# Starting the next pair's first key block one tile earlier, and alternating the two heads on VectorE

## The chip, the cores and the metric

The kernel runs on one core of one Trainium2 chip. The metric is the device time of the whole program in microseconds, median of several runs. The core has five engines that run their own instruction streams in order and meet only through semaphores: TensorE (PE in the profile), VectorE (DVE), ScalarE (ACT), GpSimd (POOL) and SyncE (SP, which only issues DMAs here).

## What is computed

A transformer layer with adaptive layer norm: an attention whose heads are mixed before and after the softmax, then a mixture of eight experts with a shared expert. The change touches only the attention. There are two batch rows of 512 tokens, 16 heads of 16 channels, rank 2 for each cross-head product. Cut to what matters:

```python
def _cross_head_proj(inputs, qw1, qw2, kw1, kw2, qdd, kdd):
    h_q = einsum('bnts,btin->btsi', inputs, qw1)
    out = inputs + einsum('btsi,btin->bnts', h_q, qw2)
    h_k = einsum('bnts,bsin->btsi', inputs, kw1)
    out = out + einsum('btsi,bsin->bnts', h_k, kw2)
    out = out + inputs * qdd[...] + inputs * kdd[...]
    return out
logits = einsum('bnth,bnsh->bnts', q, k)
logits = _cross_head_proj(logits, pre_*)
probs  = softmax(where(causal, logits, min))
probs  = _cross_head_proj(probs, post_*)
o      = einsum('bnts,bnsh->bnth', probs, v)
```

So each head's logits get a sum over two hidden maps weighted per query (HQ) and two weighted per key (HK), and each head's probabilities are added into two hidden maps per query (Hp) and two per key (Hk).

## The kernel before

**Tiling.** For each of the two batch rows `b` a loop of 32 steps runs over 8 pairs of heads `q` and, within a pair, over 4 tiles `t` of 128 queries (`u = 4 * q + t`). By causality tile `t` has `128 * (t + 1)` key columns: 128, 256, 384, 512. The loop is written out, so each engine has one straight list of instructions. "Tile 1" below means all that the engine's list holds for a step with `t = 1`. In each step every engine works on this tile's logits, and also on an older one's transposed probabilities (five steps back, `T_LAG` and `K_LAG`), which belong to key block `s = (t - 1) mod 4` with `128 * (4 - s)` columns: 128, 512, 384, 256 in tiles 0, 1, 2, 3.

**One step on each engine, in list order.**

- ScalarE: `products(u + 1)` (L641, L643: two scaled copies of HQ for each head, `128 * (t + 2)` columns; they seed the next tile's logits), `transposed(u - 5)` (L671: copies the transposed probabilities out of PSUM banks 4 and 5, one for each head), `exponentials(u)` (L662, one for each head, with a short instruction that reads out the row sum), and in tiles 1 and 2 `key_product(q + 1, 0)` and `(q + 1, 1)` (L651, L652: two scaled copies of the first key block of HK, 512 columns, for one head of the next pair). Every eighth step also `own_copied` (L677), behind tile 1 of the pairs 1, 3, 5, 7.
- TensorE: `logits(u)` (L1241 q times k; L1249 adds the first key block KZ; L1253 the other key blocks through the diagonal matrices DG; L1254 the mask), `transposes(u - 5)` (L1265), `values(u - 6)` (L1278).
- VectorE: `sums_inverted(u - 1)` (L916, the reciprocal of the row sums), `logits(u)` (L906, for each head a custom instruction that adds the two halves of the logits and takes the row minimum, and a short one that reads the minimum out), `key_sums(u - 5)` (L939, four instructions: two for each head, adding into Hk), `query_sums(u - 1)` (L927, four instructions, adding into Hp). Every eighth step also `own_outputs` (L948, L949), behind tile 2 of the odd pairs.
- GpSimd: `sum_weights(u - 1)` (L479, L482: from the reciprocals, the weights of `query_sums` and the scaled diagonals of `transposes`), `diagonals(q + 1, t)` in tiles 1 to 3 (L465), and in tiles 2 and 3 `key_sum(q + 1, 0)` and `(q + 1, 1)` (L471), which adds the two halves of a key product into KZ.

**What orders them.** ScalarE's `exponentials` waits, head by head, for VectorE's `logits` (`logit_read`). VectorE's `key_sums` waits, head by head, for ScalarE's `transposed` (`pt_ready`). TensorE's first logits of a pair wait until both KZ of the pair are there (`kz_ready`, at L1249). A sum into Hk or Hp waits for the sum of the other head before it on the same engine (`hk_added`, `hp_added`), since both add into the same place.

## Time and profile before

| | |
|---|---|
| median of 3 runs | 692.74 us (689.31 to 697.89) |
| the profiled execution's own time | 689.83 us |
| its span in the profile | 688.2 us |
| pairs 1 to 6 of batch row 0 | 134.19 to 256.58 us, 122.39 us |
| pairs 1 to 6 of batch row 1 | 386.78 to 508.72 us, 121.94 us |
| mean TensorE clock granted | 0.934 of full speed; 1.00 in both of these stretches |

The 1.6 us between the own time and the span lie around the profiled span. A pair is counted on VectorE from the reciprocal (L916) of its tile 0, which opens VectorE's tile 1, to that of the next pair. The two stretches of pairs 1 to 6 are the steady part of the loop; pair 0 fills the pipeline, pair 7 has no next pair to prepare.

### The profile page before, as it was taken

Reading aid. Unit: us, or ns where it says so; the run is one execution under the profiler, and the core shown is the slowest. Engines: PE = TensorE matmul, PEld = TensorE weight load, DVE = VectorE, ACT = ScalarE, POOL = GpSimd, SP = SyncE. Lnnn points to the kernel's source line nnn. Section 1 sums busy time; section 2 is a strip of 40 time slices with the busy share of each in tenths; the row PEclk is TensorE's granted clock in tenths of the full one; section 3 lists DMA queues with packets and bytes.
Section 4 is the critical chain, followed back from the end, with each engine's and each line's share of the span. In section 5 each row is a group of like instructions: output and inputs, shape, how many; then the busy total and the mean of one; then the engine's idle time right before and its main releaser. Section 6 shows DMA issues by size and latency. Waiting matters only on the chain.

```text
span 688.2 us, 11376 instructions
## 1 busy us (share of the span) xinstructions
PE 585.1 (85%) x3544; PEld 430.8 (63%) x3545; DVE 487.6 (71%) x1272; ACT 378.9 (55%) x946; POOL 196.5 (29%) x307
## 2 busy tenths in 40 slices
PE   3999995899999998777968899999997785999980
PEld 1887754676776776465736677677766464655550
DVE  5454862799999999665833899999999446654333
ACT  2545627788889884211636888888882211223320
POOL 1001313334434343001405334344342002351104
PEclk8999997999999999899996999999998897699995
DMA  8200010000000000000030220000000420022314
GB/s 299 80 2 0 1 32 0 17 17 16 10 9 16 17 1 1 0 1 1 16 104 3 62 62 17 17 17 3 16 1 1 146 85 0 9 100 62 79 47 133
DMA packets 20791, 25.80 MB, mean 37 GB/s; under 512 B 3328, under 2 KB 16640, under 8 KB 20736
## 3 DMA queue, kind: packets, MB, share of 16 engines
q1 hardware_dynamic: 19200, 20.92, 10.0%
q0 software_dynamic: 1536, 4.20, 2.2%
q8 instruction: 28, 0.46, 0.3%
q14 instruction: 27, 0.22, 0.1%
HBM read 14.62 MB, written 6.29 MB: 30 GB/s over the span
## 4 chain that ended last, share of the span: by engine, by line
PE 39%; issue 24%; POOL 19%; DVE 12%; DMA 2%; ACT 2%; SPq 1%; POOLq 0%; DVEq 0%; ACTq 0%
POOL DG L465 6%; POOL big L471 5%; PE bank L1410 4%; PE bank L1323 3%; PE bank L1328 3%; PE bank L1253 3%; PE bank L1212 3%; PE bank L1133 2%; PE bank L1426 2%; PE bank L1201 2%; POOL RD L482 2%; PE bank L1142 2%; DVE late L939 2%; PE bank L1265 2%; DVE early L927 2%
## 5 line engine op out<-in xcount | busy, mean ns | idle before, releaser
L939 DVE SCALAR_TENSOR_TENSOR late<-bank,W,late 128x512 f32<-128x512 f32 (+3 forms) x256 | 129.0, 546 | 16.2 <-ACT big L671 5.2
L1253 PE MATMUL bank<-DG,HK 128*128 128x128 f32 x768 | 105.8, 283 | 0.0
L1253 PEld LDWEIGHTS bank<-DG,HK 128*128 128x128 f32 x768 | 98.0, 200 | 0.0
L1249 PE MATMUL bank<-ident,big 128*128 128x128 f32 x256 | 60.7, 327 | 23.7 <-POOL big L471 23.7
L1249 PEld LDWEIGHTS bank<-ident,big 128*128 128x128 f32 x256 | 40.7, 200 | 54.4 <-POOL big L471 26.3
L641 ACT ACTIVATE bank<-HQ,W 128x128 f32<-128x128 f32 (+3 forms) x128 | 61.8, 513 | 19.1 <-PE bank L1228 19.1
L479 POOL TENSOR_TENSOR w1r<-W,rsum 128x4 f32<-128x4 f32 x64 | 12.9, 202 | 193.2 <-DVE rsum L916 193.2
L927 DVE SCALAR_TENSOR_TENSOR early<-big,w1r,early 128x128 f32<-128x128 f32 (+3 forms) x128 | 65.5, 553 | 1.1
L1241 PE MATMUL bank<-KCg,QCg 32*128 32x128 f32 (+3 forms) x256 | 52.8, 488 | 10.8 <-ACT Y L643 7.8
L465 POOL TENSOR_TENSOR DG<-ident,W 128x512 f32<-128x512 f32 x48 | 49.9, 1043 | 9.3 <-DVE big L850 9.3
L471 POOL TENSOR_TENSOR big<-big,kz_other 128x512 f32<-128x512 f32 x32 | 40.6, 1269 | 35.9 <-ACT kz_other L652 35.9
L671 ACT ACTIVATE PT<-bank 128x512 f32<-128x512 f32 (+1 forms) x64 | 31.1, 488 | 34.7 <-PE bank L1265 34.5
L1241 PEld LDWEIGHTS bank<-KCg,QCg 32*128 32x128 f32 x256 | 19.7, 186 | 36.6 <-issue 36.3
L662 ACT ACTIVATE big<-big,rowmin 128x128 f32<-128x128 f32 (+3 forms) x64 | 35.3, 554 | 8.3 <-DVE rowmin L906 8.1
L450 POOL COPY late<-big 128x256 f32<-128x256 f32 x8 | 4.8, 602 | 121.7 <-issue 62.8
L1057 DVE SCALAR_TENSOR_TENSOR Y<-Y,bank 128x256 f32<-128x256 f32 x24 | 10.1, 420 | 36.6 <-ACT Y L729 36.6
L927 DVE SCALAR_TENSOR_TENSOR early<-X,w1r,early 128x128 f32<-128x128 f32 (+3 forms) x64 | 34.1, 573 | 0.0
L927 DVE SCALAR_TENSOR_TENSOR early<-late,w1r,early 128x128 f32<-128x128 f32 (+3 forms) x64 | 32.5, 549 | 1.1
L734 ACT ACTIVATE hT<-bank 128x256 f32<-128x256 f32 x24 | 9.2, 384 | 42.9 <-PE bank L1417 42.9
L703 ACT ACTIVATE hT<-bank 128x256 f32<-128x256 f32 x8 | 3.1, 384 | 53.3 <-PE bank L1334 53.3
L1410 PE MATMUL bank<-big,O 128*128 x64 | 30.6, 601 | 0.3 <-issue 0.2
L968 DVE TENSOR_TENSOR ou<-bank,W 128x256 f32<-128x256 f32 x16 | 6.1, 420 | 32.2 <-PE bank L1328 32.2
(235 smaller groups left out, 1400.9 us busy)
## 6 DMA issues: line engine op xcount, KB each, us to landing
slots_in<-late SPq DMA_DIRECT2D x1, 2048.0 KB, 12.0
QCg<-QC SPq DMA_DIRECT2D x16, 128.0 KB, 2.2
KCg<-KC SPq DMA_DIRECT2D x16, 128.0 KB, 2.3
big<-in_gate_w SPq DMA_DIRECT2D x8, 256.0 KB, 3.6
big<-in_up_w SPq DMA_DIRECT2D x8, 256.0 KB, 3.7
big<-in_down_w SPq DMA_DIRECT2D x8, 256.0 KB, 4.9
DG<-slots_in POOLq DMA_DIRECT2D x16, 128.0 KB, 2.5
slots_out<-PT SPq DMA_DIRECT2D x16, 128.0 KB, 2.0
```

What stands on the lines that cost most here:

```text
L465: pool.tensor_tensor(DG[:, q % 2, s, :, :, :], bc(bc(ident[:, :], 1, 2), 1, R), bc(w2, 3, P), ALU.mult).then_inc(pair_ready, 1)
L471: pool.tensor_tensor(z, z, kz_other[:, :], ALU.add).then_inc(kz_ready, 1)
L641: act.activation(bank[u % 2 * 2 + j][:, 0:P * (t + 1)], HQ[:, 0, TRI[t]:TRI[t + 1]], ACT.Copy, scale=weight(b * TI + t, 0, 2, 2 * q + j))
L662: act.activation(x, x, ACT.Exp, bias=rowmin[:, t, j:j + 1], scale=-1.0, accum_out=rowsum[:, t, j:j + 1]).then_inc(exp_done, 1)
L671: act.activation(PTS[u % 2][j][:, 0:P * (TI - s)], bank[4 + j][:, 0:P * (TI - s)], ACT.Copy).then_inc(pt_ready, 1)
L927: ins = dve.scalar_tensor_tensor(hp, XH[q % 2][j][:, TRI[t]:TRI[t + 1]], w1r[:, t, r, j:j + 1], hp, ALU.mult, ALU.add)
L939: ins = dve.scalar_tensor_tensor(hk, bank[4 + j][:, 0:P * (TI - s)], weight(b * TI + s, 3, r, 2 * q + j), hk, ALU.mult, ALU.add)
L1212: mm = pe.matmul(bank[HK_BANKS[n]][:, 0:P * (TI - s)], KW[:, r * KT + k, P * s:P * (s + 1)], QT[:, k, P * s:T], start=(k == 0), stop=(k == ...
L1241: pe.matmul(bank[u % 2 * 2 + j][:, 0:P * (t + 1)], QCg[row:row + 32, P * t:P * (t + 1)], KCg[row:row + 32, 0:P * (t + 1)], start=False, st ...
L1249: pe.matmul(bk[:, 0:P], KZ[p][j][:, P * t:P * (t + 1)], ident[:, :], start=False, stop=False, skip_group_check=True)
L1253: pe.matmul(bk[:, s * P:(s + 1) * P], HK[:, r, off:off + P], DG[:, p, s, r, j, :], start=False, stop=False, skip_group_check=True)
L1410: mm = pe.matmul(bank[j % 2][:, :], src[:, c, :], w[:, c, :], start=(c == 0), stop=(c == KT - 1))
```

## The change

Three lists change. No instruction is added or removed on TensorE, ScalarE or GpSimd; VectorE does the same arithmetic, with one more wait a step (`w1r_ready`, now asked for each head).

- ScalarE: the two key products of the next pair move from tiles 1 and 2 to tiles 0 and 1.
- GpSimd: the two key sums move from tiles 2 and 3 to tiles 1 and 2, and stand ahead of the diagonals there.
- VectorE: instead of logits of both heads, key sums of both, query sums of both, the order is logits of head 0, key sums of head 0, logits of head 1, query sums of head 0, key sums of head 1, query sums of head 1.

```diff
@@ GpSimd
                     if u >= 1:
                         sum_weights(u - 1)
+                    if 1 <= t <= 2 and q + 1 < PAIRS:
+                        key_sum(q + 1, t - 1)
                     if t >= 1 and q + 1 < PAIRS:
                         diagonals(q + 1, t)
-                    if t >= 2 and q + 1 < PAIRS:
-                        key_sum(q + 1, t - 2)
@@ ScalarE
                     if u < STEPS:
                         exponentials(u)
-                        if 1 <= t <= 2 and q + 1 < PAIRS:
-                            key_product(q + 1, t - 1)
+                        if t <= 1 and q + 1 < PAIRS:
+                            key_product(q + 1, t)
@@ VectorE (logits, key_sums and query_sums now take the head j and do one head)
                 for u in range(STEPS + O_LAG + 1):
                     if 0 <= u - 1 < STEPS:
                         sums_inverted(u - 1)
-                    if u < STEPS:
-                        logits(u)
-                    if 0 <= u - K_LAG < STEPS:
-                        key_sums(u - K_LAG)
+                    for j in range(2):
+                        if u < STEPS:
+                            logits(u, j)
+                        if j == 1 and 0 <= u - 1 < STEPS:
+                            query_sums(u - 1, 0)
+                        if 0 <= u - K_LAG < STEPS:
+                            key_sums(u - K_LAG, j)
                     if 0 <= u - 1 < STEPS:
-                        query_sums(u - 1)
+                        query_sums(u - 1, 1)
```

VectorE's list in tile 1 of a later pair, before. `bank2` and `bank3` hold the logits of heads 0 and 1, `bank4` and `bank5` their transposed probabilities; `late4` is Hk, `early` is Hp; ISA is the custom instruction of `logits` and its short readout:

```order
L906 ISA big,rowmin<-bank2,hT 128x256 [waits hp_added,logit_mm,pt_mm]
L906 ISA rowmin 128x1
L906 ISA big,rowmin<-bank3,Y 128x256 [waits hp_added,logit_mm,pt_mm]
L906 ISA rowmin 128x1
L939 SCALAR_TENSOR_TENSOR late4<-bank4,W,late4 128x512 [waits hk_added,pt_ready]
L939 SCALAR_TENSOR_TENSOR late4<-bank4,W,late4 128x512
L939 SCALAR_TENSOR_TENSOR late4<-bank5,W,late4 128x512 [waits hk_added,pt_ready]
L939 SCALAR_TENSOR_TENSOR late4<-bank5,W,late4 128x512
L927 SCALAR_TENSOR_TENSOR early<-big,w1r,early 128x128 [waits hp_added,w1r_ready]
L927 SCALAR_TENSOR_TENSOR early<-big,w1r,early 128x128
```

The logits of head 1 come right behind those of head 0. And the same place now:

```order
L905 ISA big,rowmin<-bank2,hT 128x256 [waits hp_added,logit_mm,pt_mm]
L905 ISA rowmin 128x1
L936 SCALAR_TENSOR_TENSOR late4<-bank4,W,late4 128x512 [waits hk_added,pt_ready]
L936 SCALAR_TENSOR_TENSOR late4<-bank4,W,late4 128x512
L905 ISA big,rowmin<-bank3,Y 128x256 [waits hp_added,logit_mm,pt_mm]
L905 ISA rowmin 128x1
L925 SCALAR_TENSOR_TENSOR early<-big,w1r,early 128x128 [waits hp_added,w1r_ready]
L925 SCALAR_TENSOR_TENSOR early<-big,w1r,early 128x128
L936 SCALAR_TENSOR_TENSOR late4<-bank5,W,late4 128x512 [waits hk_added,pt_ready]
```

The logits of head 1 now stand behind the key sums of head 0, which wait for ScalarE's copy (`pt_ready`).

ScalarE's list from the exponentials of tile 0 to the first copy of tile 1, in a later pair, before:

```order
L662 ACTIVATE big,rowsum<-big,rowmin 128x128 [waits logit_read,rsum_ready]
L662 ACTIVATE big,rowsum<-big,rowmin 128x128 [waits logit_read]
L641 ACTIVATE bank0<-HQ,W 128x384 [waits logit_read]
L641 ACTIVATE bank1<-HQ,W 128x384
L643 ACTIVATE X<-HQ,W 128x384 x2
L671 ACTIVATE PT<-bank4 128x512 [waits pt_mm,pv_mm]
```

Four products of 384 columns stand between the second exponential and the copy. Now:

```order
L662 ACTIVATE big,rowsum<-big,rowmin 128x128 [waits logit_read,rsum_ready]
L662 ACTIVATE big,rowsum<-big,rowmin 128x128 [waits logit_read]
L651 ACTIVATE big<-HK,W 128x512 [waits kz_ready,logit_read]
L652 ACTIVATE kz_other<-HK,W 128x512
L641 ACTIVATE bank0<-HQ,W 128x384 [waits logit_read]
L641 ACTIVATE bank1<-HQ,W 128x384
L643 ACTIVATE X<-HQ,W 128x384 x2
L671 ACTIVATE PT<-bank4 128x512 [waits pt_mm,pv_mm]
```

A key product has come in between. GpSimd's list in tiles 1 and 2 of pair 1, where KZ is `big`, before:

```order
L482 TENSOR_TENSOR Y<-ident,rsum 128x256 [waits pt_mm]
L465 TENSOR_TENSOR DG<-ident,W 128x512 [waits logit_read]
L479 TENSOR_TENSOR w1r<-W,rsum 128x4 [waits hp_added,rsum_ready]
L482 TENSOR_TENSOR Y<-ident,rsum 128x256 [waits pt_mm]
L465 TENSOR_TENSOR DG<-ident,W 128x512 [waits logit_read]
L471 TENSOR_TENSOR big<-big,kz_other 128x512 [waits kz_prod]
```

The first key sum (L471) comes in tile 2, behind two diagonals (L465). Now:

```order
L482 TENSOR_TENSOR Y<-ident,rsum 128x256 [waits pt_mm]
L471 TENSOR_TENSOR big<-big,kz_other 128x512 [waits kz_prod]
L465 TENSOR_TENSOR DG<-ident,W 128x512 [waits logit_read]
L479 TENSOR_TENSOR w1r<-W,rsum 128x4 [waits hp_added,rsum_ready]
L482 TENSOR_TENSOR Y<-ident,rsum 128x256 [waits pt_mm]
L471 TENSOR_TENSOR big<-big,kz_other 128x512 [waits kz_prod]
```

Both key sums are ahead of the diagonals of their tile, and the second is done in tile 2 instead of tile 3.

## Rows read from the trace of the kernel before

**Rows 1.** The page's first part: busy time, share, instructions.
```profile
PE 585.1 (85%) x3544; PEld 430.8 (63%) x3545; DVE 487.6 (71%) x1272; ACT 378.9 (55%) x946; POOL 196.5 (29%) x307
```

**Rows 2.** Windows of pairs 1 to 6: us, busy PE, PEld, DVE, ACT, POOL, clock.
```profile
134.19:256.58 122.39, 116.73 (x884) 88.98 (x885) 116.26 (x317) 106.16 (x268) 51.13 (x78) 1.00 0.05 12
386.78:508.72 121.94, 116.64 (x884) 89.01 (x885) 116.45 (x318) 106.02 (x268) 51.15 (x78) 1.00 0.07 19
```

**Rows 3.** Instruction groups of 134.19 to 256.58 us: busy us, mean ns, idle before.
```profile
L1249 PE MATMUL bank<-ident,big 128*128 128x128 f32 x96 | 21.6, 314 | 5.7 <-POOL big L471 5.7
...
L471 POOL TENSOR_TENSOR big<-big,kz_other 128x512 f32<-128x512 f32 x12 | 15.2, 1270 | 0.0
...
L949 DVE TENSOR_TENSOR O<-bank,O 128x256 f32<-128x256 f32 x2 | 0.8, 424 | 0.1
```

**Rows 4.** VectorE's timeline, pair 2 tile 3 to pair 3 tile 2.
```profile
165.96 0.69 DVE L906 CUSTOM_DVE_ANT_0 late<-bank,Y 128x512 f32<-128x512 f32 x1
...
166.57 1.85 DVE L939 SCALAR_TENSOR_TENSOR late<-bank,W,late 128x256 f32<-128x256 f32 x4
168.34 1.14 DVE L927 SCALAR_TENSOR_TENSOR early<-X,w1r,early 128x384 f32<-128x384 f32 x2
...
170.84 0.29 DVE L906 CUSTOM_DVE_ANT_0 big<-bank,X 128x128 f32<-128x128 f32 x1
...
171.06 1.32 DVE L939 SCALAR_TENSOR_TENSOR late<-bank,W,late 128x128 f32<-128x128 f32 x4
172.29 1.40 DVE L927 SCALAR_TENSOR_TENSOR early<-X,w1r,early 128x512 f32<-128x512 f32 x2
173.73 1.41 DVE L927 SCALAR_TENSOR_TENSOR early<-late,w1r,early 128x512 f32<-128x512 f32 x2
175.06 0.16 DVE L916 RECIPROCAL rsum<-rowsum 128x2 f32<-128x2 f32 x1
...
175.47 0.42 DVE L906 CUSTOM_DVE_ANT_0 big<-bank,Y 128x256 f32<-128x256 f32 x1
175.81 0.09 DVE L906 DVE_READ_ACCUMULATOR2_ANT rowmin<- 128x1 f32 x1
175.81 2.92 DVE L939 SCALAR_TENSOR_TENSOR late<-bank,W,late 128x512 f32<-128x512 f32 x4
178.65 1.25 DVE L927 SCALAR_TENSOR_TENSOR early<-big,w1r,early 128x128 f32<-128x128 f32 x4
...
180.35 0.56 DVE L906 CUSTOM_DVE_ANT_0 big<-bank,X 128x384 f32<-128x384 f32 x1
...
181.30 1.14 DVE L939 SCALAR_TENSOR_TENSOR late<-bank,W,late 128x384 f32<-128x384 f32 x2 [0.39 <-ACT big L671]
```

**Rows 5.** ScalarE's timeline, pair 3, tiles 0 to 2.
```profile
171.43 0.39 ACT L662 ACTIVATE big<-big,rowmin 128x128 f32<-128x128 f32 x1
...
171.81 1.07 ACT L641 ACTIVATE bank<-HQ,W 128x384 f32<-128x384 f32 x2
172.82 1.10 ACT L643 ACTIVATE X<-HQ,W 128x384 f32<-128x384 f32 x2
173.88 0.60 ACT L671 ACTIVATE PT<-bank 128x512 f32<-128x512 f32 x1
...
175.65 0.51 ACT L662 ACTIVATE big<-big,rowmin 128x256 f32<-128x256 f32 x1 [0.34 <-DVE rowmin L906]
...
176.15 0.49 ACT L662 ACTIVATE big<-big,rowmin 128x256 f32<-128x256 f32 x1
...
176.65 0.70 ACT L651 ACTIVATE big<-HK,W 128x512 f32<-128x512 f32 x1
...
177.87 0.57 ACT L677 ACTIVATE big<-bank 128x512 f32<-128x512 f32 x1
178.35 1.29 ACT L641 ACTIVATE bank<-HQ,W 128x512 f32<-128x512 f32 x2
...
180.80 0.84 ACT L671 ACTIVATE big<-bank 128x384 f32<-128x384 f32 x2
```

More of the change, by code:

```diff
@@ L895, in _, with logits @@
                 dve.sem_inc(dve_step, 1)
-                def logits(u):
+                def logits(u, j):
                     t, q = at(u)
                     U = b * STEPS + u
-                    for j in range(2):
-                        dve.wait_ge(logit_mm, 2 * U + j + 1)
-                        after(dve, pt_mm, 2 * (U - 2 * TI) + j + 1)
-                        after(dve, hp_added, 2 * (U - 2 * TI) + j + 1)
-                        dve.sem_inc(dve_step, 1)
-                        dve.tensor_tensor_reduce(out=XH[q % 2][j][:, TRI[t]:TRI[t + 1]], in0=bank[u % 2 * 2 + j][:, 0:P * (t + 1)], in1=ZT[u % 2][j][:, 0:P * (t + 1)],
-                                                 scale=1.0, scalar=3e38, op0=ALU.add, op1=ALU.min,
-                                                 accum_out=rowmin[:, t, j:j + 1]).then_inc(logit_read, 1)
+                    dve.wait_ge(logit_mm, 2 * U + j + 1)
+                    after(dve, pt_mm, 2 * (U - 2 * TI) + j + 1)
+                    after(dve, hp_added, 2 * (U - 2 * TI) + j + 1)
+                    dve.sem_inc(dve_step, 1)
+                    dve.tensor_tensor_reduce(out=XH[q % 2][j][:, TRI[t]:TRI[t + 1]], in0=bank[u % 2 * 2 + j][:, 0:P * (t + 1)], in1=ZT[u % 2][j][:, 0:P * (t + 1)],
+                                             scale=1.0, scalar=3e38, op0=ALU.add, op1=ALU.min,
+                                             accum_out=rowmin[:, t, j:j + 1]).then_inc(logit_read, 1)
                 def sums_inverted(u):
@@ L916, in sums_inverted, with query_sums @@
                     dve.reciprocal(rsum[:, t, :], rowsum[:, t, :]).then_inc(rsum_ready, 1)
-                def query_sums(u):
+                def query_sums(u, j):
                     t, q = at(u)
@@ L922, in query_sums, with key_sums @@
                     dve.wait_ge(w1r_ready, U + 1)
[L923 to L930 removed]
+                    after(dve, hp_added, 2 * U + j)
+                    for r in range(R):
+                        hp = Hp[:, r, TRI[t]:TRI[t + 1]]
+                        ins = dve.scalar_tensor_tensor(hp, XH[q % 2][j][:, TRI[t]:TRI[t + 1]], w1r[:, t, r, j:j + 1], hp, ALU.mult, ALU.add)
+                    ins.then_inc(hp_added, 1)
+                def key_sums(u, j):
                     s, q = at(u)
                     U = b * STEPS + u
[L934 to L940 removed]
+                    dve.wait_ge(pt_ready, 2 * U + j + 1)
+                    after(dve, hk_added, 2 * U + j)
+                    for r in range(R):
+                        hk = Hk[:, r, TRK[s]:TRK[s + 1]]
+                        ins = dve.scalar_tensor_tensor(hk, bank[4 + j][:, 0:P * (TI - s)], weight(b * TI + s, 3, r, 2 * q + j), hk, ALU.mult, ALU.add)
+                    ins.then_inc(hk_added, 1)
                 def own_outputs(g):
```

14 lines of the change are left out of this document (removed).

## The prediction

> **What bounds the kernel now.** I read the busy shares first. Over the whole span TensorE is busy 85% and VectorE 71% [rows 1], which says little, because the attention loop is one stage among several. The windows of pairs 1 to 6 say more: in 122.39 us TensorE is busy 116.73, VectorE 116.26 and ScalarE 106.16 [rows 2], so 95%, 95% and 87%. Three engines are nearly full, and no single one carries the loop; one pair takes 122.39 / 6 = 20.40 us, in batch row 1 20.32 us. Then I read who waits. In the six pairs TensorE loses 5.7 us at L1249, waiting for GpSimd's L471 [rows 3]: the next pair's first key block. VectorE loses two kinds of time. At the switch from head 0 to head 1 it waits for its own last result. In [rows 4] the pair of L927 from 172.29 takes 1.44 us until the next begins, the pair behind it, with nothing to wait for, 1.33: 0.12 lost. Four L939 of 512 columns take 178.65 - 175.81 = 2.84 us, four times 0.66 is 2.65: 0.19 lost. And at 181.30 VectorE stood 0.39 us until ScalarE's copy (L671) was there [rows 4].
>
> That last wait shows the mechanism on which I base everything. ScalarE's list is in order: exponentials of a tile, key product, the next products, and only then the copy that VectorE's key sums need. Follow it from 175.65 [rows 5]: two exponentials of 0.50 until 176.65, the key product until 177.87 (1.22), the own copy until 178.35 (0.48), four products of 512 columns until 180.80 (2.45), the first of two copies of 384 (0.84 for both, which overlap by 0.09, so 0.47), and VectorE starts 0.03 later, at 181.30. All of these times add up without a gap. So from the logits of tile 1 on VectorE to its key sums in tile 2 there is a chain of some 5.7 us on ScalarE, and before the change VectorE has just about as much other work to fill it: four key sums and four query sums, which come behind the logits of both heads.
>
> **What the change does, part by part.**
>
> *The key sums on GpSimd and their wait on TensorE.* L471 takes 1.27 us [rows 3] and now comes in tile 2 instead of 3. The wait of TensorE at L1249 should go altogether: 5.7 us a batch row at most, 11.4 in all, if TensorE set the pace. GpSimd is busy 51.13 of 122.39 us [rows 2], so standing ahead of the diagonals costs nothing; if that cover failed, TensorE would wait for a diagonal at most 1.27 us a tile.
>
> *VectorE's own waits.* With the heads alternating, a sum of head 1 finds that of head 0 long done. That takes away 0.19 + 0.12 = 0.31 us a step, 1.24 a pair. The added wait for `w1r_ready` is already met when it comes, and VectorE's queue behind it holds only key sums; between zero and 0.12 us, the size of a wait just shown, I take zero. The Trainium skill, "VectorE: DVE Perf Modes", section "The DRAIN you can't avoid", says that the semaphore costs nothing extra between chained operations, as the next one has to wait for the pipeline in any case. This trace does not agree, by the 0.12 and 0.19 us just read. By that rule the sums below would keep this time, 0.62 us more a pair in tiles 3 and 0, and the total would be some 7 us higher.
>
> *The new round between VectorE and ScalarE.* This is the term that decides. In the new list the logits of head 1 stand behind the key sums of head 0. Those wait for ScalarE's copy; the copy stands behind ScalarE's second exponential of the tile before; and that one waits for the logits of head 1 of the tile before. So there is a closed round from tile to tile, from one end of head 1's logits to the next, and each tile takes at least that long. Before, the logits of head 1 did not wait for the copy, so the chain had two tiles to run in.
>
> Round from tile 0 to tile 1: hand-over to ScalarE 0.10 (the minimum is out at 175.81 - 0.34 + 0.09 = 175.56 for head 0, the exponential starts 175.65), second exponential 0.38 (171.43 to 171.81), key product 1.22, new here, products of 384 columns 2.02 (twice the 1.01 between 171.81 and 172.82), first copy of 512 0.60 [rows 5]; hand-over to VectorE 0.03, two key sums of 512 1.32, logits of head 1 0.34 + 0.09 (175.47 to 175.81, and the readout) [rows 4]. Sum 6.10 us. VectorE's own work from end to end of the same stretch: query sums of 512 2 x 1.32, key sums of 128 behind them 2 x 0.26 (1.23 for four, less the 0.19), reciprocal 0.08 (0.16 less the overlap of 0.08), logits 0.33 and 0.34 (head 0's are about 0.01 shorter throughout), key sums of 512 1.32 [rows 4], sum 5.24. The round binds, by 0.86. Without the key product it would be 4.88 and would not.
>
> Round from tile 1 to tile 2: 0.10, exponential 0.50, key product 1.22, products of 512 2.45, copy 0.47 [rows 5], 0.03, key sums of 384 1.14 - 0.08 = 1.06, logits 0.56 - 0.08 + 0.09 = 0.57 [rows 4]: 6.40 us, and in odd pairs 0.48 for the own copy, 6.88. VectorE's own: query sums of 128 four times 0.26, key sums of 512 1.32, 0.08, logits 0.46 and 0.48, key sums of 384 1.06: 4.46. The round binds by 1.94, in odd pairs 2.42.
>
> Tile 2 to 3: VectorE's own work is 2 x 0.79 for query sums of 256, key sums of 384 1.06, 0.08, logits 0.60 and 0.61, key sums of 256 0.79 (1.77 for four from 166.57 to 168.34, less 0.19, halved) [rows 4]: 4.72. ScalarE's round there, estimated along the widths (products 0.43 less for each 128 columns less, from 2.45 and 2.02; exponential 0.12 more; copy 0.13 less), is 0.10 + 0.62 + 1.16 + 0.34 + 0.03 + 0.79 + 0.70 = 3.7. VectorE binds. In odd pairs the own outputs add two instructions of 0.42 [rows 3], 0.80 with the wait between them: 5.52. Tile 3 to 0: 2 x 1.06 (L927 of 384, 1.14 less 0.08), 0.79, 0.08, 0.20, 0.22 (170.84 to 171.06), 0.52: 3.93 [rows 4], and VectorE binds.
>
> *The sum.* An even pair takes 6.10 + 6.40 + 4.72 + 3.93 = 21.15 us, an odd one 6.10 + 6.88 + 5.52 + 3.93 = 22.43. Three of each are 130.7 us, against 122.39 and 121.94 [rows 2]: + 8.3 and + 8.8, together + 17.1. The gains of the two parts above are already inside, since VectorE's own work is counted without its waits and TensorE, with 116.7 / 6 = 19.5 us of busy time a pair, never sets the end. Pair 0 has no key sums on VectorE until its end, and pair 7 has no key product: VectorE saves its waits there and loses something similar in tile 1, so I put both at zero, within 2 us either way. The profiled execution's 689.83 becomes 706.9; the median of the runs shown, 692.74, would become 709.8. I take **708 us** between them, 2.5% slower.
>
> **The rivals.**
>
> *The change works as its two savings suggest.* If the round did not close, because ScalarE got ahead of VectorE, TensorE would set the pace: it loses its 5.7 us in each batch row and runs at its busy time. The time would be 689.8 - 11.4 = 678 us. For it speaks that TensorE is busy 95%, and ScalarE idle 13% [rows 2]. Against it, ScalarE cannot get ahead: its exponential of head 1 needs VectorE's logits of the same tile. The Trainium skill, "Perfetto Trace Analysis", section "Identifying the Most-Contended Engine", would have one find the bottleneck by occupancy and optimize that engine first; by it ScalarE's waits would be free, and this rival's time the result. The row at 181.30, where a 95% busy engine waits for an 87% busy one, speaks against it.
>
> *Only one of the two rounds binds.* The key product of tile 0 may find more slack than I count, if VectorE's tile 0 is longer than its 5.24. Then a pair is 0.86 shorter, 12 pairs are 10.3 us, and the time is 697 to 698 us, within 2% of before. It decides as soon as ScalarE's round in tile 0 is below 5.24. Against it: each part of the 6.10 is a duration from a row.
>
> *The clock falls.* TensorE would then idle some 2.3 us a pair instead of 0.9. In these windows the granted clock was 1.00 [rows 2], over the whole span 0.934. If each of 12 pairs lost a further 1.5 us to stretches at half clock (1.2 instead of 2.4 GHz), the time would be 708 + 18 = 726. It decides only where TensorE is late for ScalarE's copy, with over 3 us of slack in most tiles.
>
> *The change doesn't take TensorE's wait away.* The key sum could be as late as before, if GpSimd waited for ScalarE's product. That costs nothing here, as the round above doesn't run through TensorE: the same 708.
>
> **How the numbers follow.** The forecast, with and without that last case, has 0.65; the first rival 0.12, the single round 0.17, the clock 0.06. 8 in 10 is held by **698 to 722 us**: from the single round to the upper price of VectorE's waits and half of the clock's. A measurement of this kernel tells about 2% from no change, so below 679 is faster and above 707 slower. Some of the forecast lies inside 2%, as its sum is only 0.5% above that bound: faster 0.10, same 0.28, slower 0.62.
>
> **What the changed profile would show.** Pairs of about 21.2 and 22.4 us in turn on VectorE. Its wait for L671 ahead of the key sums: some 0.9 us in tile 1, 1.9 to 2.4 in tile 2, none in tiles 3 and 0. ScalarE's second exponential (head 1) waiting for the logits, where before only the first did. No wait of TensorE for L471 in the pairs; instead, waits for ScalarE's products (L643). No 0.19 and 0.12 at the switch of heads. The prediction is wrong if the first key sums of tiles 1 and 2 start without a wait, or if pairs take under 20.4 us.

## The result and the profile after

The changed kernel takes **713.48 us** (median of four runs, 710.93 to 716.64), the kernel before, run in turn with it on the same chip, 691.18 us (689.31 to 697.89). The ratio, taken over all these runs, is **1.0307**, with a 95% interval of 1.0223 to 1.0391. The change costs 3.1%. The prediction was 708 us in a range of 698 to 722, with slower by over 2% as the likeliest case.

The profiled execution took 710.93 us, its span is 709.3 us (688.2 before), its mean granted TensorE clock 0.921 (0.934 before). The busy time of the changed kernel as a whole, which answers to [rows 1]:

```profile
PE 598.9 (84%) x3544; PEld 440.8 (62%) x3545; DVE 479.5 (68%) x1272; ACT 381.4 (54%) x946; POOL 197.8 (28%) x307
```

Nothing is to be seen there but lower shares of a longer span. The windows say where the time is (stretch, its us, then busy us of PE, PEld, DVE, ACT and POOL, the granted clock, DMA share, GB/s). The first two rows are pairs 1 to 6 of the two batch rows and answer to [rows 2]; then come pair 4 (even) and pair 3 (odd) of batch row 0, pair 2 of it, and the stretch at the lower clock where its pair 1 ends and pair 2 begins:

```profile
135.13:268.79 133.66, 122.75 (x886) 93.36 (x884) 113.14 (x317) 106.18 (x267) 51.14 (x78) 0.97 0.05 11
397.59:530.15 132.56, 122.46 (x884) 93.75 (x883) 113.01 (x318) 106.41 (x267) 51.13 (x78) 0.97 0.07 17
...
203.53:225.03 21.50, 19.48 (x146) 14.67 (x144) 18.68 (x53) 17.38 (x45) 8.52 (x13) 1.00 0.06 13
181.29:203.53 22.24, 20.07 (x150) 15.09 (x148) 19.35 (x56) 17.98 (x46) 8.52 (x13) 1.00 0.06 13
157.78:181.29 23.51, 22.33 (x164) 17.61 (x162) 18.53 (x54) 17.61 (x45) 8.52 (x13) 0.95 0.05 12
...
153.40:160.20 6.80, 6.80 (x32) 5.47 (x29) 4.87 (x17) 4.40 (x12) 2.95 (x6) 0.50 0.01 2
```

Against [rows 2] the six pairs are 133.66 - 122.39 = 11.3 us and 132.56 - 121.94 = 10.6 us longer. Together that is 21.9 us, and the span grew by 21.1: all of the loss lies in the steady part of the loop, and the rest gave 0.8 us back. VectorE and ScalarE do the same work as before (113.1 and 106.2 us busy; VectorE's 116.26 of before fell to what the finer waits below show too, 112.9, so a wait for its own last result was partly counted as busy). TensorE's busy time rose from 116.73 to 122.75 us with the same work, as its clock was at 0.97 on average. So the extra time is waiting, and some of it a slower TensorE.

Who waits, by groups of 135.13 to 268.79 us (busy us, mean ns, then the idle time before them and its releaser), answering to [rows 3]:

```profile
L936 DVE SCALAR_TENSOR_TENSOR late<-bank,W,late 128x512 f32<-128x512 f32 x24 | 16.9, 743 | 7.4 <-ACT PT L671 7.4
L936 DVE SCALAR_TENSOR_TENSOR late<-bank,W,late 128x384 f32<-128x384 f32 x24 | 13.7, 613 | 11.2 <-ACT big L671 11.2
L936 DVE SCALAR_TENSOR_TENSOR late<-bank,W,late 128x256 f32<-128x256 f32 x24 | 10.5, 479 | 1.9 <-ACT PT L671 1.9
...
L1249 PE MATMUL bank<-ident,big 128*128 128x128 f32 x96 | 22.2, 321 | 0.0
```

VectorE's key sums (L936, formerly L939) wait 7.4 us in tile 1, 11.2 in tile 2 and 1.9 in tile 3, all for ScalarE's copy (L671). The 5.7 us that TensorE lost at L1249 are gone. Two of TensorE's waits took their place, neither of which the kernel before has in its pairs 1 to 6; the list of waits of the same stretch (us in total, times, longest) has them:

```profile
PE bank L1265 <- DVE late L936: 7.6, 6, 1.4
...
PE bank L1241 <- ACT Y L643: 1.9, 5, 0.5
```

TensorE's timeline has two of the first kind, ahead of pair 2 and of pair 5:

```profile
152.69 0.49 PE L1265 MATMUL bank<-RD,late 128*128 128x128 f32 x2 [1.18 <-DVE late L936]
...
219.96 0.49 PE L1265 MATMUL bank<-qkw_s,big 128*128 128x128 f32 x2 [1.18 <-DVE late L936]
```

The transposes write into the PSUM banks of the two heads, and must wait until the key sums have read them. With the heads in turn, two query sums stand ahead of the key sums of head 1 in a step, so its bank comes free later.

The closed round can be followed link by link. VectorE's timeline from tile 0 of pair 3 to tile 0 of pair 5 (start, duration) shows the logits of head 1, L905 on the second bank, and three of the key sums that waited; its first part answers to [rows 4]:

```profile
177.91 0.28 DVE L905 CUSTOM_DVE_ANT_0 big<-bank,X 128x128 f32<-128x128 f32 x1
...
182.50 1.41 DVE L936 SCALAR_TENSOR_TENSOR late<-bank,W,late 128x512 f32<-128x512 f32 x2 [0.72 <-ACT PT L671]
183.82 0.41 DVE L905 CUSTOM_DVE_ANT_0 big<-bank,Y 128x256 f32<-128x256 f32 x1
...
189.44 1.14 DVE L936 SCALAR_TENSOR_TENSOR late<-bank,W,late 128x384 f32<-128x384 f32 x2 [2.13 <-ACT big L671]
190.50 0.55 DVE L905 CUSTOM_DVE_ANT_0 big<-bank,X 128x384 f32<-128x384 f32 x1
...
195.86 0.68 DVE L905 CUSTOM_DVE_ANT_0 big<-bank,Y 128x512 f32<-128x512 f32 x1
...
200.16 0.28 DVE L905 CUSTOM_DVE_ANT_0 late<-bank,X 128x128 f32<-128x128 f32 x1
...
206.07 0.41 DVE L905 CUSTOM_DVE_ANT_0 late<-bank,Y 128x256 f32<-128x256 f32 x1
...
212.27 0.55 DVE L905 CUSTOM_DVE_ANT_0 late<-bank,X 128x384 f32<-128x384 f32 x1
...
216.57 0.88 DVE L936 SCALAR_TENSOR_TENSOR late<-bank,W,late 128x256 f32<-128x256 f32 x2 [0.45 <-ACT PT L671]
217.36 0.68 DVE L905 CUSTOM_DVE_ANT_0 late<-bank,Y 128x512 f32<-128x512 f32 x1
...
221.66 0.29 DVE L905 CUSTOM_DVE_ANT_0 big<-bank,X 128x128 f32<-128x128 f32 x1
```

And ScalarE's timeline of pair 3 between these logits, answering to [rows 5], with one row of pair 2's tile 1 ahead and one of pair 4's tile 3 behind:

```profile
160.28 0.60 ACT L671 ACTIVATE PT<-bank 128x512 f32<-128x512 f32 x1 [1.80 <-PE bank L1265]
...
184.28 0.51 ACT L662 ACTIVATE big<-big,rowmin 128x256 f32<-128x256 f32 x1 [0.84 <-DVE rowmin L905]
184.79 0.71 ACT L651 ACTIVATE big<-HK,W 128x512 f32<-128x512 f32 x1
...
186.01 0.57 ACT L677 ACTIVATE big<-bank 128x512 f32<-128x512 f32 x1
186.49 1.29 ACT L641 ACTIVATE bank<-HQ,W 128x512 f32<-128x512 f32 x2
...
188.94 0.84 ACT L671 ACTIVATE big<-bank 128x384 f32<-128x384 f32 x2
...
216.16 0.77 ACT L671 ACTIVATE PT<-bank 128x256 f32<-128x256 f32 x2 [1.42 <-PE bank L1265]
```

VectorE's logits of head 1 at 183.82 release ScalarE's second exponential at 184.28 (it had waited 0.84). Behind that follow without a gap the key product, the own copy, the products and, at 188.94, the copy; 0.50 later VectorE's key sums begin, and behind them the logits of head 1 at 190.50. In tiles 1 and 2 each engine waits for the other once.

### The profile page after: what moved, and what is told of

Its sections match the earlier page's. It is cut to its first block, busy times and chain, and to the rows that moved or that the text cites. A ratio compares the mean times of both kernels' runs of the same rounds, so it can differ in the third digit from the quotient of the medians.

```text
span 709.3 us, 11440 instructions
## 1 busy us (share of the span) xinstructions
PE 598.9 (84%) x3544; PEld 440.8 (62%) x3545; DVE 479.5 (68%) x1272; ACT 381.4 (54%) x946; POOL 197.8 (28%) x307
## 4 chain that ended last, share of the span: by engine, by line
PE 55%; DVE 16%; ACT 12%; issue 9%; POOL 3%; DMA 2%; SPq 1%; DVEq 0%; POOLq 0%; ACTq 0%
PE bank L1253 10%; PE bank L1265 5%; DVE late L936 4%; PE bank L1241 4%; PE bank L1410 4%; PE bank L1249 4%; DVE early L925 3%; PE bank L1323 3%; ACT bank L641 3%; PE bank L1328 2%; PE bank L1212 2%; PE bank L1133 2%; PE bank L1201 2%; PE bank L1426 2%; PE bank L1190 2%
## 5 line engine op out<-in xcount | busy, mean ns | idle before, releaser
L936 DVE SCALAR_TENSOR_TENSOR late<-bank,W,late 128x512 f32<-128x512 f32 (+3 forms) x256 | 128.8, 546 | 46.0 <-ACT big L671 25.6
L1253 PE MATMUL bank<-DG,HK 128*128 128x128 f32 x768 | 108.5, 287 | 0.0
L1253 PEld LDWEIGHTS bank<-DG,HK 128*128 128x128 f32 x768 | 100.3, 203 | 0.0
L1249 PE MATMUL bank<-ident,big 128*128 128x128 f32 x256 | 63.1, 338 | 12.7 <-POOL big L471 12.7
L1249 PEld LDWEIGHTS bank<-ident,big 128*128 128x128 f32 x256 | 42.3, 208 | 43.7 <-issue 20.5
L671 ACT ACTIVATE PT<-bank 128x512 f32<-128x512 f32 (+1 forms) x64 | 30.4, 486 | 42.1 <-PE bank L1265 42.0
L465 POOL TENSOR_TENSOR DG<-ident,W 128x512 f32<-128x512 f32 x48 | 49.9, 1043 | 8.1 <-DVE big L850 8.1
L471 POOL TENSOR_TENSOR big<-big,kz_other 128x512 f32<-128x512 f32 x32 | 40.6, 1269 | 36.4 <-ACT kz_other L652 36.4
L1265 PE MATMUL bank<-RD,late 128*128 128x128 f32 x160 | 24.6, 285 | 12.0 <-DVE late L936 12.0
L1265 PE MATMUL bank<-qkw_s,big 128*128 128x128 f32 x128 | 27.1, 295 | 7.9 <-DVE late L936 7.9
## 6 DMA issues: line engine op xcount, KB each, us to landing
slots_in<-late SPq DMA_DIRECT2D x1, 2048.0 KB, 11.9
```

Source lines behind the costliest of these rows:

```text
L465: pool.tensor_tensor(DG[:, q % 2, s, :, :, :], bc(bc(ident[:, :], 1, 2), 1, R), bc(w2, 3, P), ALU.mult).then_inc(pair_ready, 1)
L471: pool.tensor_tensor(z, z, kz_other[:, :], ALU.add).then_inc(kz_ready, 1)
L671: act.activation(PTS[u % 2][j][:, 0:P * (TI - s)], bank[4 + j][:, 0:P * (TI - s)], ACT.Copy).then_inc(pt_ready, 1)
L936: ins = dve.scalar_tensor_tensor(hk, bank[4 + j][:, 0:P * (TI - s)], weight(b * TI + s, 3, r, 2 * q + j), hk, ALU.mult, ALU.add)
L1249: pe.matmul(bk[:, 0:P], KZ[p][j][:, P * t:P * (t + 1)], ident[:, :], start=False, stop=False, skip_group_check=True)
L1253: pe.matmul(bk[:, s * P:(s + 1) * P], HK[:, r, off:off + P], DG[:, p, s, r, j, :], start=False, stop=False, skip_group_check=True)
```

## The experiments

Each ratio is against the kernel before, run in turn with the experiment on the same chip. To compare kernels inside the loop I take the length of an even and an odd pair at full TensorE clock, from VectorE's reciprocal of tile 0 to the next pair's; the kernel before has 19.82 and 20.81 us, the changed one 21.50 and 22.24.

### The two halves of the change apart

**Only the keys earlier** (VectorE's order as before):

```diff
@@ kernel before, ScalarE
-                        if 1 <= t <= 2 and q + 1 < PAIRS:
-                            key_product(q + 1, t - 1)
+                        if t <= 1 and q + 1 < PAIRS:
+                            key_product(q + 1, t)
@@ GpSimd
+                    if 1 <= t <= 2 and q + 1 < PAIRS:
+                        key_sum(q + 1, t - 1)
                     if t >= 1 and q + 1 < PAIRS:
                         diagonals(q + 1, t)
-                    if t >= 2 and q + 1 < PAIRS:
-                        key_sum(q + 1, t - 2)
```

> The key products and key sums one tile earlier, VectorE's order as before. Theory (a closed round, made by the key sums of head 0 standing ahead of the logits of head 1): no round closes here, so no slowdown; TensorE's wait for L471 goes, VectorE keeps its 0.31 us a step: pairs of 20.0 to 20.3 us, ratio to before 0.985 to 1.00. Rival (the longer list of ScalarE in tile 0 alone is the cause): most of the 22 us stay, ratio 1.015 to 1.03.

Measured: 701.74 us, ratio **1.0117** (1.0081 to 1.0153). This was a miss: the move alone makes the kernel slower, though TensorE's wait for L471 is gone from the pairs. Pairs take 20.38 and 21.57 us. VectorE's timeline of pair 4, tile 2, and ScalarE's of the same place:

```profile
204.82 2.39 DVE L939 SCALAR_TENSOR_TENSOR late<-bank,W,late 128x384 f32<-128x384 f32 x4 [0.67 <-ACT big L671]
```

```profile
200.63 0.72 ACT L651 ACTIVATE big<-HK,W 128x512 f32<-128x512 f32 x1 [0.65 <-POOL big L471]
...
204.31 0.84 ACT L671 ACTIVATE big<-bank 128x384 f32<-128x384 f32 x2
```

In the kernel before an even pair had next to no such wait and an odd one 0.39 [rows 4]; here it is 0.67 and 1.15. By the trace two chains lead to it. One runs over GpSimd: both heads' key products use one scratch tile (`kz_other`), so the second product waits until GpSimd has added the first, and GpSimd starts that only when VectorE's reciprocal of the same step is out. ScalarE waited 0.30 us there in four of the six pairs, 0.65 in one. (The kernel before has this wait too, 0.30 to 0.79 us, but at the product in tile 2, behind the copy of that tile.) The other is ScalarE's list itself. It now holds a key product in tile 0 as well, 1.22 us, and runs without a wait from the exponentials of tile 0 over those of tile 1 to that point. Taking GpSimd's wait away would give back only the 0.30 in most pairs.

**Only the alternation** (the keys as before, the changed kernel with the diff above reversed):

> VectorE's new order alone, key products in tiles 1 and 2 and key sums in tiles 2 and 3 as before. Theory: the round of tile 1 to 2 still closes over key product and products (stall of 1.7 us in even and 2.2 us in odd pairs ahead of the key sums of 384), that of tile 0 to 1 doesn't (5.24 of own work against 4.88); tile 2 to 3 gets the second key product (about 5.0 against 4.72). Pairs of 20.6 to 21.3 us, ratio 1.005 to 1.02. Rival (the move is the cause): ratio 0.98 to 1.00, pairs of 19.2 to 20.3 us.

Measured: 725.98 us, ratio **1.0473** (1.0398 to 1.0548). The mechanism is as expected, the size is not. Windows of a pair at full clock, of pair 4, and of the stretch ahead of it:

```profile
157.10:178.23 21.13, 19.28 (x146) 14.57 (x144) 18.87 (x54) 17.62 (x44) 8.51 (x13) 1.00 0.06 14
200.62:224.47 23.85, 22.36 (x146) 16.84 (x145) 18.90 (x53) 17.73 (x44) 8.52 (x13) 0.86 0.05 12
197.60:202.60 5.00, 5.00 (x24) 4.29 (x21) 3.50 (x9) 2.48 (x6) 1.75 (x3) 0.50 0.00 0
```

The pairs at full clock are 21.12 and 22.39 us, as the closed round has it. But nine of the twelve lose a further 1.9 to 2.7 us in tile 1. Pair 4's timelines of TensorE and VectorE:

```profile
193.80 0.49 PE L1249 MATMUL bank<-ident,big 128*128 128x128 f32 x2 [1.74 <-POOL big L471]
...
195.53 0.58 PE L1265 MATMUL bank<-RD,late 128*128 128x128 f32 x2 [0.58 <-DVE late L936]
```

```profile
203.74 1.41 DVE L936 SCALAR_TENSOR_TENSOR late<-bank,W,late 128x512 f32<-128x512 f32 x2 [2.64 <-ACT PT L671]
```

TensorE waits 1.74 us for the key sum and 0.58 for the bank; then its clock is granted at 0.50, the lower of its two levels (1.2 instead of 2.4 GHz), its transposes are late, and the copy and the key sums behind them too. In the changed kernel only a wait of the second kind is left, and less time goes to the lower clock. So the halves are not additive: the move costs 1.2% alone, the alternation 4.7%, both 3.1%. Given the alternation, the move saves 1.6%, and all of it in the stretches at the lower clock: at full clock an even and an odd pair together take 43.51 us with the alternation alone and 43.74 with both.

### The place at which the round closes

**Only the sums alternate**: the logits of both heads come first again, then the sums of head 0 and of head 1. ScalarE's second exponential no longer depends on the key sums.

```diff
@@ changed kernel, VectorE
+                    if u < STEPS:
+                        for j in range(2):
+                            logits(u, j)
                     for j in range(2):
-                        if u < STEPS:
-                            logits(u, j)
-                        if j == 1 and 0 <= u - 1 < STEPS:
-                            query_sums(u - 1, 0)
                         if 0 <= u - K_LAG < STEPS:
                             key_sums(u - K_LAG, j)
-                    if 0 <= u - 1 < STEPS:
-                        query_sums(u - 1, 1)
+                        if 0 <= u - 1 < STEPS:
+                            query_sums(u - 1, j)
```

> The changed kernel with one difference: the logits of both heads come first on VectorE, and only the sums alternate (key sums of head 0, query sums of head 0, key sums of head 1, query sums of head 1). Theory: no round closes, the 0.31 us a step are saved and TensorE's wait for L471 is gone; pairs of 19.2 to 19.7 us, ratio 0.975 to 0.985 (674 to 681 us on the scale of 691). Rival (any order with the early key product is held up by ScalarE): pairs above 20.4 us, ratio above 1.00.

Measured: 694.91 us, ratio **1.0044** (1.0017 to 1.0071). The stalls went as expected. The groups of pairs 1 to 6 answer to those of the changed kernel above:

```profile
L936 DVE SCALAR_TENSOR_TENSOR late<-bank,W,late 128x512 f32<-128x512 f32 x24 | 16.8, 741 | 1.1 <-ACT PT L671 0.6
L936 DVE SCALAR_TENSOR_TENSOR late<-bank,W,late 128x384 f32<-128x384 f32 x24 | 13.6, 607 | 1.5 <-ACT big L671 1.5
```

From 7.4 to 1.1 and from 11.2 to 1.5 us: it is the place of head 1's logits that closes the round, since nothing else differs. But the time came out above the expected range, as pairs take 20.35 and 21.01 us. VectorE's timeline and GpSimd's, pair 2, tile 1:

```profile
156.80 1.41 DVE L936 SCALAR_TENSOR_TENSOR late<-bank,W,late 128x512 f32<-128x512 f32 x2
...
158.13 1.39 DVE L925 SCALAR_TENSOR_TENSOR early<-X,w1r,early 128x128 f32<-128x128 f32 x2
```

```profile
156.84 1.27 POOL L471 TENSOR_TENSOR big<-big,kz_other 128x512 f32<-128x512 f32 x1
158.07 1.04 POOL L465 TENSOR_TENSOR DG<-ident,W 128x512 f32<-128x512 f32 x1
```

Two query sums of 128 columns take 1.39 us instead of the 0.60 that they take elsewhere, when a GpSimd instruction starts just ahead of them: the first starts 0.06 us behind GpSimd's L465 (158.07). The key sums at 156.80, under a GpSimd instruction as long, take their usual 1.41. A query sum reads both of its tensors from SBUF, a key sum one of them from PSUM. Over all 256 query sums of the trace, what each took beyond the usual time of its width comes to 17.3 us, on 29 of them; in the changed kernel it is 3.3. Of the 29, 25 start inside a GpSimd instruction, and each takes longer by what is left of that instruction less 0.19 us: with 0.99 us left by 0.80, with 0.58 by 0.39, with 0.47 by 0.28. The other four start 0.01 to 0.02 us ahead of one and are lengthened alike.

**The same with the keys as before**:

> As e3_sums_alternate, with key products and key sums where they were before. Theory: VectorE saves its 0.31 us a step, but TensorE still waits for L471 at each pair; pairs of 19.4 to 20.1 us, ratio 0.98 to 0.995. If TensorE's wait is off the path, it is as fast as e3; if VectorE's waits are off the path, it is as slow as before.

Measured: 693.84 us, ratio **1.0026** (0.9997 to 1.0056), again above the expected range. Pairs take 20.21 and 21.00 us; 28 query sums are 11.9 us too long together, here beside the key sums of GpSimd.

**The sums alternate, and no diagonals**: the previous kernel but one, without GpSimd's L465 in the pairs 2 to 7, so that those logits use older diagonals.

```diff
@@ sums alternate, GpSimd, diagonals
+                    if q < 2:
                         pool.tensor_tensor(DG[:, q % 2, s, :, :, :], ...).then_inc(pair_ready, 1)
+                    else:
+                        pool.sem_inc(pair_ready, 1)
```

> e3_sums_alternate with GpSimd's diagonals (L465) left out for pairs 2 to 7 (stale weights are used). In e3 single query sums of VectorE (two operands in SBUF) take up to 1.34 us instead of 0.35 to 0.48 where a GpSimd instruction runs at the same time, 17 us in all. Theory (the two engines share a way into SBUF): these go, pairs come to 19.3 to 19.8 us from 20.35 and 21.0, span 680 us or less. If the long ones are something else, the pairs stay at 20.3.

Measured: one run, 688.33 us. The same two sums on VectorE:

```profile
158.75 0.60 DVE L928 SCALAR_TENSOR_TENSOR early<-X,w1r,early 128x128 f32<-128x128 f32 x2
```

The excess fell from 17.3 to 2.4 us, so it is GpSimd's instruction that lengthens them; the 2.4 are left beside GpSimd's other instructions. The total missed the expectation: pairs take 19.85 and 20.62 us, as the 15 us freed were partly taken by a wait in tile 2 (about 0.8 and 1.3 us), where ScalarE's list is again the longest chain.

**Half a key product**: the changed kernel without L652 in the pairs 1 to 7, so the scratch tile keeps old values.

```diff
@@ changed kernel, ScalarE, key_product
-                    act.activation(KZ[q % 2][j], ..., scale=weight(b * TI, 1, 2, 2 * q + j))
-                    act.activation(kz_other[:, :], ..., scale=weight(b * TI, 1, 3, 2 * q + j)).then_inc(kz_prod, 1)
+                    if q == 0:
+                        act.activation(kz_other[:, :], ..., scale=weight(b * TI, 1, 3, 2 * q + j))
+                    act.activation(KZ[q % 2][j], ..., scale=weight(b * TI, 1, 2, 2 * q + j)).then_inc(kz_prod, 1)
```

> The changed kernel, with the second half of the key product (L652, 0.61 us) left out for all pairs but the first, so that key sums are computed from stale data. Theory (the round from head 1's logits through ScalarE's list back to VectorE): both rounds get 0.61 us shorter, one for one, so the stall ahead of the key sums goes from 0.80 to 0.2 us in tile 1 and from 1.74 to 1.1 (even pairs) and 2.21 to 1.6 us (odd) in tile 2; pairs of 20.3 and 21.0 us, span about 709 - 14 = 695 us. If the stalls come from TensorE or GpSimd, they hardly change and the span stays above 705.

Measured: one run, 709.17 us, a span of 707.6. The total is a miss, on the rival's side of 705; the rounds did what was expected. From one L906 of head 1 to the next (start to start, plus the change of its duration) it is 5.73 us from tile 1 to 2 (202.85 to 208.44) where the changed kernel has 6.34, and 5.42 from tile 0 to 1 (218.52 to 223.81) where it has 6.04: each round lost the 0.61 us of the one instruction, so it does run through ScalarE's key product. But pairs at full clock take 20.96 and 21.55 us, only 0.54 and 0.69 shorter than in the changed kernel, and six of twelve were longer, up to 24.1 us, with stretches at the lower clock beside them. In pair 4 the stall of tile 1 fell from 0.72 to 0.11 us and that of tile 2 from 1.66 to 0.42. Of these 1.85 us, 1.08 came back in two query sums beside GpSimd (1.39 instead of 0.77 us, 1.34 instead of 0.88), and 0.22 in tile 3, where VectorE waits 0.67 us instead of 0.45 for a copy that in turn waited 2.10 for TensorE's transposes:

```profile
202.85 0.41 DVE L906 CUSTOM_DVE_ANT_0 late<-bank,Y 128x256 f32<-128x256 f32 x1
...
203.19 1.39 DVE L926 SCALAR_TENSOR_TENSOR early<-X,w1r,early 128x128 f32<-128x128 f32 x2
...
207.38 1.14 DVE L937 SCALAR_TENSOR_TENSOR late<-bank,W,late 128x384 f32<-128x384 f32 x2 [0.42 <-ACT big L672]
208.44 0.55 DVE L906 CUSTOM_DVE_ANT_0 late<-bank,X 128x384 f32<-128x384 f32 x1
...
213.43 0.88 DVE L937 SCALAR_TENSOR_TENSOR late<-bank,W,late 128x256 f32<-128x256 f32 x2 [0.67 <-ACT PT L672]
```

### VectorE's own waits taken away in another way

**Finer waits**: the kernel before with its order kept. A sum waits for the other head's sum of the same rank alone, which writes the same place, not for both of them; every sum signals, and the counts that others wait for are doubled.

```diff
@@ kernel before, VectorE, query_sums (key_sums alike)
-                        after(dve, hp_added, 2 * U + j)
                         for r in range(R):
+                            after(dve, hp_added, (2 * U + j - 1) * R + r + 1)
                             hp = Hp[:, r, TRI[t]:TRI[t + 1]]
-                            ins = dve.scalar_tensor_tensor(...)
-                        ins.then_inc(hp_added, 1)
+                            dve.scalar_tensor_tensor(...).then_inc(hp_added, 1)
```

> The kernel before, with order unchanged; only each sum into Hk and Hp now waits for the sum of the same rank of the other head, not for both. Theory: takes away the 0.31 us a step without closing a round or moving anything into GpSimd's instructions. VectorE's steps fall from 4.49, 4.75 to 4.2, 4.45; ScalarE's chains then bind in tiles 2 and 3. Pairs of 19.3 to 20.0 us, ratio 0.98 to 0.995. If VectorE's waits are off the path, ratio 1.00.

Measured: 681.75 us (681.04 to 682.78), ratio **0.9844** (0.9800 to 0.9889), as expected. This is the best version found, and it beats both kernels. Even pairs take 19.3 to 19.6 us, odd ones 20.05. VectorE's timeline of pair 3, tile 1:

```profile
175.91 2.72 DVE L938 SCALAR_TENSOR_TENSOR late<-bank,W,late 128x512 f32<-128x512 f32 x4
178.55 1.12 DVE L927 SCALAR_TENSOR_TENSOR early<-big,w1r,early 128x128 f32<-128x128 f32 x4
```

Four key sums now take 178.55 - 175.91 = 2.64 us, where [rows 4] had 2.84.

**Finer waits with the keys earlier**, the first experiment's diff on top:

> e6_finer_waits with key products and key sums one tile earlier, as in the changed kernel. Theory: as in e1, ScalarE's chain over tiles 0 to 2 (with both key products in it) is too long for VectorE's work, which is now 0.31 us a step shorter: stalls of about 1.0 and 1.5 us ahead of the key sums of tile 2. Pairs of 19.9 to 21.3 us, slower than e6 by 0.5 to 1.5%, ratio 0.995 to 1.01.

Measured: 688.30 us, ratio **0.9953** (0.9926 to 0.9980), as expected: 1.1% above the finer waits alone, the price of the move for a second time. ScalarE waits for GpSimd here in one of the six pairs only, and still VectorE waits 0.73 to 1.30 us in tile 2. So ScalarE's own list is enough for the stall.

**Finer waits with GpSimd's key sums ahead of the diagonals**, in the tiles 2 and 3 where they were:

```diff
@@ finer waits, GpSimd
+                    if t >= 2 and q + 1 < PAIRS:
+                        key_sum(q + 1, t - 2)
                     if t >= 1 and q + 1 < PAIRS:
                         diagonals(q + 1, t)
-                    if t >= 2 and q + 1 < PAIRS:
-                        key_sum(q + 1, t - 2)
```

> e6_finer_waits with GpSimd's key sums ahead of the diagonals in tiles 2 and 3, nothing else moved. Theory: TensorE's wait for L471 at a pair's start shortens by up to the 1.04 us of a diagonal, and with it the 0.56 to 0.66 us that VectorE waits for logits (tile 3) in even pairs; pairs 0.2 to 0.5 us shorter, ratio 0.975 to 0.984. If TensorE is off the path there, as e6 (0.984).

Measured: 682.81 us, ratio **0.9865** (0.9827 to 0.9903), a miss: no gain over the finer waits. TensorE's wait for L471, which the finer waits had already brought down to 1.6 us a batch row, is gone from the pairs, without a cost on ScalarE. Four of the six even pairs are 0.2 us shorter for it, the odd ones are as long as before, and the total doesn't show it. Next to nothing of that wait was on the path.

**Finer waits with the key products in the tiles 0 and 2**, the key sums in 1 and 3 ahead of the diagonals (ScalarE's part of the edit; GpSimd's follows it):

```diff
@@ finer waits, ScalarE
-                        if 1 <= t <= 2 and q + 1 < PAIRS:
-                            key_product(q + 1, t - 1)
+                        if t % 2 == 0 and q + 1 < PAIRS:
+                            key_product(q + 1, t // 2)
```

> e6_finer_waits with the key products in tiles 0 and 2 and the key sums in tiles 1 and 3, ahead of the diagonals. Theory (ScalarE's chains, of two and three tiles, against VectorE's work in them): without a key product in tile 1 the chain to the key sums of tile 2 is 4.1 (4.5) us against about 5.0, so the stalls of 0.3 and 0.8 us there go; nothing else binds, and TensorE at 19.2 to 19.5 us a pair sets the pace. Ratio 0.965 to 0.978. Rival (ScalarE's chains are not what binds): as e10 or e6.

Measured: 688.12 us, ratio **0.9936** (0.9914 to 0.9958), a miss. The wait in tile 2 is gone as expected, but VectorE waits about 1 us for the logits of tile 3 instead (0.5 to 0.8 in the finer waits). TensorE's timeline and VectorE's of pair 4:

```profile
196.09 0.92 PE L1239 MATMUL bank<-KCg,QCg 32*128 32x384 f32 x4 [0.33 <-ACT X L643]
```

```profile
206.74 0.69 DVE L906 CUSTOM_DVE_ANT_0 late<-bank,Y 128x512 f32<-128x512 f32 x1 [0.97 <-PE bank L1252]
```

TensorE waits 0.33 us for the products that seed tile 2, which now stand behind the key product of tile 0, and from there it has no wait until the logits of tile 3, which come late. In each of the places tried, the key product delays what is next in ScalarE's list.

## Why the prediction was right, and where it missed

**The closed round** is shown, by the rows that follow it link by link, by the experiment in which the stalls vanish when head 1's logits alone are moved ahead, and by the half key product, which shortens each round by its own 0.61 us. Its terms can be held against the trace: from the start of one L905 of head 1 to the next, plus the change of its duration (0.13, 0.14, 0.13 and -0.40 us), as the prediction counted from end to end.

| From tile to tile | predicted us | measured, pairs 3 and 4 |
|---|---|---|
| 0 to 1 | 6.10 | 6.04 |
| 1 to 2, even / odd | 6.40 / 6.88 | 6.34 / 6.82 |
| 2 to 3, even / odd | 4.72 / 5.52 | **5.22** / 5.49 |
| 3 to 0 | 3.93 | 3.90 |
| pair, even / odd | 21.15 / 22.43 | 21.50 / 22.24 |

Both rounds came out 0.06 short, at the hand-over to ScalarE: the prediction took 0.10 us from a row of head 0, but head 1's minimum is out at 184.16 + 0.08 = 184.24 and the exponential starts at 184.28. The stalls in them are smaller than forecast, 0.72 us for 0.86 in tile 1 and 1.66 and 2.13 for 1.94 and 2.42 in tile 2, since VectorE's own work between them is longer than the counted 5.24 and 4.46 (two query sums take 0.77 us at 184.16, not 0.60).

**The term that was mis-sized is tile 2 to 3 of the even pairs.** The prediction said that VectorE binds there, as it checked ScalarE alone, whose round was 3.7 us. It left out TensorE, whose timeline of pair 4, tile 3, has this row:

```profile
210.94 1.13 PE L1241 MATMUL bank<-KCg,QCg 32*128 32x512 f32 x4 [0.48 <-ACT Y L643]
```

The products stand late in ScalarE's round, TensorE waits 0.48 us for them, works through the logits of tile 3 without a further wait, and reaches the transposes only at 215.40. ScalarE's copy waited 1.42 us for them until 216.16, and VectorE 0.45 until 216.57. It cost 0.50 us in an even pair; in an odd one the own outputs hide it.

**Pair 1 was counted wrong.** The prediction adds three odd pairs a batch row, each with own copy and own outputs, and the description of the kernel has them in pair 1 too. They are not there: ScalarE's first L677 is the one at 186.01, in pair 3. By the prediction's own terms pair 1 is an even one, 21.15 us and not 22.43, and its sum is 2.6 us too high. Pair 1 took 22.65 and 22.71 us all the same, some 1.2 above an even pair, behind a stretch at half clock at its start (132.8 to 136.2 and 395.7 to 399.1 us). The kernel before has 20.97 there against 19.82 in an even pair, at a granted clock of 1.00. That the forecast for it came out within 0.3 us is luck.

**The clock is the larger miss.** The measured pairs sum to 133.66 + 132.56 = 266.2 us, 4.7 above the predicted 2 x 3 x (21.15 + 22.43) = 261.5. The six even pairs from 2 to 6 give 2.1 of it, the four odd ones from 3 on take 0.8 off, pair 1 gives 0.5, and 2.9 lie in three pairs with a stretch at half clock in or just ahead of them: 2.0 in pair 2 of batch row 0, 0.4 each in pairs 4 and 6 of batch row 1. The prediction kept the clock out of the sum and gave it 0.06 as a rival at 1.5 us a pair. In the dearest case, at 152.69 TensorE had just waited 1.18 us for the bank, the clock was at 0.50 from 153.40 to 160.20, and ScalarE's copy came 1.80 late at 160.28, where the prediction counted on over 3 us of slack. Why it fell there and not behind the same 1.18 us at 219.96, when the next pair ran at full clock, is open.

**TensorE's wait at L1249** went as predicted, and so did VectorE's own waits: the step without a stall, tile 3 to 0, fell from 4.49 to 4.16 us between reciprocals, by 0.33 where 0.31 was predicted. That the first would not help inside the round was right. Where no round closes, the prediction let it stand as a gain of up to 5.7 us a batch row. No run shows one: with the wait gone by the early key products the kernel is 1.2% slower, and with the 1.6 us a batch row gone that the finer waits had left of it, as fast as with them. And the prediction put no price on the early key product outside the closed round. With VectorE's order as before it costs 1.2% all the same, over a chain of three tiles and over the shared scratch tile. The prediction never drew these, as it looked for rounds from tile to tile only.

**The rivals.** That only one round binds, and that the change works as its savings suggest, have both fallen: VectorE stalls in tiles 1 and 2 of every pair from 1 to 6. For the second the Trainium skill was named, "Perfetto Trace Analysis", section "Identifying the Most-Contended Engine", by which the engine with the highest occupancy is the one to optimize first, and TensorE is judged by MFU (the share of its peak arithmetic rate) and by its weight loads rather than by its matmuls' busy time. By the weight loads TensorE has 88.98 of 122.39 us, 73%, so VectorE with 95% comes first. For the kernel before the runs agree: the finer waits, which relieve VectorE, gave 1.6%, and TensorE without its wait gave nothing that a total shows. For the changed kernel the shares don't tell: VectorE has 85% and ScalarE 79% of the six pairs, while a round through both sets the time. The last rival, that TensorE's wait is not taken away, was priced at the same 708 us. The alternation alone comes nearest to that case, with the key products in their old places too, and it takes 726. At full clock its pairs are as long as those of the changed kernel, so the wait costs nothing on the round; what it lacks is the clock.

**The rule on semaphores.** The sum took 0.31 us a step out, against the Trainium skill, "VectorE: DVE Perf Modes", section "The DRAIN you can't avoid", by which a semaphore between chained VectorE operations costs nothing extra. The finer waits decide it for this kernel: the same operations in the same order, with each wait aimed one instruction further back and twice as many signals, are 1.6% faster. The signals cost nothing that shows; the wait for the instruction just ahead does.

## What to carry to other kernels

When an instruction is put between two others on an in-order engine, look for what the engine that it waits for needs from the second: if there is such a thing, the two lists close into a round, and the period is the sum of the round, however idle either engine is. Write the round's links down as terms, over one step and over several, with the third engine and every shared scratch buffer in it. To lose a wait of an engine for its own last result, first aim the wait at the instruction that really conflicts; that leaves the order of every list alone.
